# Projection and attention in one block, with values kept on chip and scores for the maximum as 64-row tiles of two heads

### What does this kernel compute?

```python
def _L0_attn_ref(x, w_q, w_k, w_v, w_o):          # x: (4, 512, 256)
    q = (x @ w_q.T).reshape(B, S, 16, 16)         # k and v in the same way
    ...
    scores = jnp.einsum('bqhd,bkhd->bhqk', q, k) * 16 ** -0.5
    weights = jax.nn.softmax(scores, axis=-1)
    out = jnp.einsum('bhqk,bkhd->bqhd', weights, v)
    return out.reshape(B, S, 256) @ w_o.T
```

### What was edited?

`project` goes into `attend`'s block, on the same semaphores, buffers of scores and queue. V stays on chip for all four sequences (`V`, 4 sequences by 16 heads) and is neither stored nor loaded. `hi` and `lo` have one buffer instead of two, and each of their four quarters is stored by itself. The loads of step 0 are issued after the stores of the second sequence.

Even heads now stand in partitions 0 to 63 and odd heads in 64 to 127. A score product for the maximum takes 64 partitions instead of 96, and the two of a pair stand in different halves of the array; the second product takes all 128. In the other half of a head's Q stand the negated maxima (or zeros), against one row of ones in K. ScalarE writes them for the even heads and VectorE for the odd ones, straight from the transposed tile; the DMA of the maxima and the one of zeros go. The loads of Q and K are ten pieces per step instead of five, each of two heads. TensorE's loop over the steps is unrolled.

```diff
-def project(nc, xt, wq, wk, wv, kaux, Q, K, zero, fill, qd, kd, vd):
...
-        V = sb("a_v", [P, RING, TT, HG * 2 * DH])
-        mrow = sb("a_mrow", [HG, RING, S])
-        mx = sb("a_mx", [P, RING, TT, HG])
+        V = sb("a_v", [P, B, TT, HEADS * 2 * DH])
+        mx = sb("a_mx", [P, RING, TT, P])
...
+        hi = sb("a_hi", [P, NP, S], F32R)
+        xT = E[:, 0:B * DC].rearrange("p (b c) s -> p b c s", b=B)
+        Wq, Wk, Wv = (E[:, B * DC + n].rearrange("p (c d) -> p c d", c=DC) for n in range(3))
+        lo = E[:, NE - NP:NE].bitcast(F32R)
...
+            def store_parts(b):
+                for n in range(NP):
+                    to = (qd, kd)[n // 2].rearrange("(b j g) s e h q -> b j s g (e h) q", b=B, j=2)[b, n % 2]
+                    for part, (src, done) in enumerate(((hi, hi_done), (lo, lo_done))):
+                        sp.wait_ge(done, NP * b + n + 1)
+                        sp.dma_start(to[part],
+                                     src[:, n].bitcast(F32)).then_inc(part_stored[n], 16)
             def load(at):
+                if at.fixed and at.n % NG == 0 and at.n < RING + 1:
+                    for n in range(NP):
+                        sp.wait_ge(part_stored[n], 16 * 2 * (1 if at.n == 0 else B))
                 if not at.first(RING):
-                    sp.wait_ge(weighed, TT * (at.n - (RING - 1)))
...
+                    sp.wait_ge(rescored, NE * (at.n - (RING - 1)))
+                rows = lambda a, s0, s1, u: a[bass.ds(at.n, 1), s0:s1, :, u::2].rearrange("a s e h q -> (a s e) h q")
+                here = group_in[at.slot]
+                for u in range(2):
+                    at0 = HALF * u
+                    Qf, Kf = Q[:, at.slot, u::2].bitcast(F32), K[:, at.slot, u::2].bitcast(F32)
+                    sp.dma_start(Qf[at0:at0 + 2 * DH], rows(qd, 0, 2, u)).then_inc(here, 16)
+                    sp.dma_start(Qf[at0 + 2 * DH:at0 + 3 * DH], rows(qd, 1, 2, u)).then_inc(here, 16)
+                    sp.dma_start(Qf[at0 + 3 * DH:at0 + 4 * DH], rows(qd, 0, 1, u)).then_inc(here, 16)
+                    sp.dma_start(Kf[at0:at0 + 2 * DH], rows(kd, 0, 2, u)).then_inc(here, 16)
+                    sp.dma_start(Kf[at0 + 2 * DH:at0 + 4 * DH], rows(kd, 0, 2, u)).then_inc(here, 16)
+            for b in range(B):
+                store_parts(b)
+                if b == 1:
+                    load(At(0, 0, RING))
...
-                if at.back(1).within(STEPS):
-                    sp.wait_ge(negated, at.n)
-                    slot = at.back(1).slot
-                    sp.dma_start(Q[KP:KP + HG, slot].bitcast(F32),
-                                 repeated(mrow[:, slot], 1, HG)).then_inc(max_in[slot], 16)
...
             def score(at, i):
...
-                for h in range(2):
-                    hh = 2 * pair + h
-                    last = nc.tensor.matmul(psS[:, pair, h], Q[0:KR, at.slot, hh, qt * P:(qt + 1) * P],
-                                            K[0:KR, at.slot, hh], start=True, stop=True)
+                for u in range(2):
+                    hh = 2 * pair + u
+                    last = nc.tensor.matmul(psS[:, pair, 1 - u], Q[main(u), at.slot, hh, qt * P:(qt + 1) * P],
+                                            K[main(u), at.slot, hh], start=True, stop=True)
...
-                    last = nc.tensor.transpose(psO[0:HG, qt * P:(qt + 1) * P], mx[:, at.slot, qt], ident[:])
+                    last = nc.tensor.transpose(psO[:, qt * P:(qt + 1) * P], mx[:, at.slot, qt], ident[:])
...
-                    nc.tensor.matmul(psT[:, i % NT], K[0:KR, at.slot, i % HG, kt * P:(kt + 1) * P],
-                                     Q[0:KR, at.slot, i % HG], start=True, stop=True).then_inc(rescored, 1)
+                    nc.tensor.matmul(psT[:, i % NT], K[:, at.slot, i % HG, kt * P:(kt + 1) * P],
+                                     Q[:, at.slot, i % HG], start=True, stop=True).then_inc(rescored, 1)
...
                 if finishing:
-                    pe.wait_ge(max_in[f.slot], 16 * f.uses())
+                    pe.wait_ge(shifted0, f.n + 1)
+                    pe.wait_ge(shifted1, f.n + 1)
...
-            def negate(at):
+            def shift(at):
                 act.wait_ge(turned, at.n + 1)
-                nc.scalar.activation(mrow[:, at.slot], psO[0:HG], ACT.Copy, scale=-1.0).then_inc(negated, 1)
+                nc.scalar.activation(Q[main(1), at.slot, 0::2], repeated(psO[main(1)], 1, 2), ACT.Copy,
+                                     scale=-1.0).then_inc(shifted0, 1)
...
+            def shift(at):                                    # VectorE
+                dve.wait_ge(turned, at.n + 1)
+                nc.vector.tensor_scalar(Q[main(0), at.slot, 1::2], repeated(psO[main(0)], 1, 2), -1.0, None,
+                                        ALU.mult).then_inc(shifted1, 1)
...
-                        nc.vector.tensor_reduce(mx[:, at.slot, qt, 2 * pair:2 * pair + 2], psS[:, pair], AX,
+                        nc.vector.tensor_reduce(mx[:, at.slot, qt, 2 * DH * pair::HALF], psS[:, pair], AX,
                                                 ALU.max).then_inc(maxed, 1)
```

More of the change, by code:

```diff
@@ L67 @@
 RING = 4
-KP = 4 * DH
-KR = 96
+HALF = P // 2
 def repeated(ap, at, count):
@@ L241, in run_steps, with attend @@
         step(At(0, n, ring))
-def attend(nc, ident_d, Q, K, zero, qd, kd, vd, od, fill, pool, pool_filled, prefetch):
+def attend(nc, xt, wq, wk, wv, ident_d, Q, K, qd, kd, od, fill, pool, pool_filled, prefetch):
     NE = TT * HG
@@ L251, in attend @@
     TILE_PAIRS = TT * HG // 2
+    NP = 4
+    main = lambda u: slice(HALF * u, HALF * (u + 1))
     with ExitStack() as ctx:
@@ L264, in attend @@
         const_in = sem("a_const_in")
+        x_in = [sem(f"a_x_in{b}") for b in range(B)]
+        w_in = [sem(f"a_w_in_{n}") for n in "qkv"]
+        v_ones, mx_zero, fill_zero, shift_zero, shift_one = (
+            sem(f"a_{n}") for n in ("v_ones", "mx_zero", "fill_zero", "shift_zero", "shift_one"))
+        qk_made, v_made, hi_done, lo_done, v_done = (
+            sem(f"a_{n}") for n in ("qk_made", "v_made", "hi_done", "lo_done", "v_done"))
+        part_stored = [sem(f"a_part_stored{n}") for n in range(NP)]
         group_in = [sem(f"a_group_in{r}") for r in range(RING)]
-        max_in = [sem(f"a_max_in{r}") for r in range(RING)]
-        scored, maxed, turned, negated = sem("a_scored"), sem("a_maxed"), sem("a_turned"), sem("a_negated")
+        scored, maxed, turned, shifted0, shifted1 = (
+            sem(f"a_{n}") for n in ("scored", "maxed", "turned", "shifted0", "shifted1"))
         rescored, expd, weighed = sem("a_rescored"), sem("a_expd"), sem("a_weighed")
@@ L270, in attend @@
         inverted = sem("a_inverted")
-        LOADS = 7
-        run = lambda eng, step: run_steps(eng, step, RING, RING, (STEPS - RING) // RING - 1, STEPS + 3)
+        LOADS = 10
+        LAST = STEPS + 3
+        run = lambda eng, step: run_steps(eng, step, RING, RING, (STEPS - RING) // RING - 1, LAST)
         block = ctx.enter_context(nc.Block())
@@ L276, in _ @@
         def _(sp):
-            sp.dma_start(ident[:], ident_d).then_inc(const_in, 16)
+            sp.dma_start(Wq, wq).then_inc(w_in[0], 16)
+            sp.dma_start(xT[:, 0], xt[0]).then_inc(x_in[0], 16)
+            sp.dma_start(Wk, wk).then_inc(w_in[1], 16)
+            sp.dma_start(Wv, wv).then_inc(w_in[2], 16)
+            for b in range(1, B):
+                sp.dma_start(xT[:, b], xt[b]).then_inc(x_in[b], 16)
+            sp.dma_start(ident[:], ident_d).then_inc(const_in, 16)
+            def store_parts(b):
[5 more added lines that the diff above has]
+                                     src[:, n].bitcast(F32)).then_inc(part_stored[n], 16)
@@ L279, in load @@
             def load(at):
+                if at.fixed and at.n % NG == 0 and at.n < RING + 1:
+                    for n in range(NP):
+                        sp.wait_ge(part_stored[n], 16 * 2 * (1 if at.n == 0 else B))
                 if not at.first(RING):
-                    sp.wait_ge(weighed, TT * (at.n - (RING - 1)))
-                rows = lambda a, s0, s1: a[bass.ds(at.n, 1), s0:s1].rearrange("a s e h q -> (a s e) h q")
-                Qf, Kf, here = Q[:, at.slot].bitcast(F32), K[:, at.slot].bitcast(F32), group_in[at.slot]
@@ L285, in load @@
-                sp.dma_start(Qf[0:2 * DH], rows(qd, 0, 2)).then_inc(here, 16)
-                sp.dma_start(Qf[2 * DH:3 * DH], rows(qd, 1, 2)).then_inc(here, 16)
-                sp.dma_start(Qf[3 * DH:KP], rows(qd, 0, 1)).then_inc(here, 16)
-                sp.dma_start(Kf[0:2 * DH], rows(kd, 0, 2)).then_inc(here, 16)
-                sp.dma_start(Kf[2 * DH:KP], rows(kd, 0, 2)).then_inc(here, 16)
-                sp.dma_start(Qf[KP:KP + HG], zero[:]).then_inc(here, 16)
-                sp.dma_start(V[:, at.slot], vd[bass.ds(at.n, 1)].rearrange("a p t e -> (a p) t e")).then_inc(here, 16)
@@ L293, in _ @@
-            load(At(0, 0, RING))
+                    sp.wait_ge(rescored, NE * (at.n - (RING - 1)))
```

(145 more changed lines are left out.)

### What did one profiled run look like?

How to read it: one execution, slowest core, us unless ns; L and a number is a source line. 1 busy time by engine, 2 the same in 40 slices (tenths; PEclk the granted TensorE clock), 3 DMA queues, 4 the chain that set the end, 5 groups by cost and what they waited for, 6 DMA issues and landing times. The chain is left out here.

```text
span 1109.6 us, 17283 instructions
## 1 busy us (share of the span) xinstructions
PE 839.9 (76%) x4098; PEld 576.7 (52%) x4098; DVE 527.8 (48%) x1271; ACT 430.6 (39%) x946; POOL 389.9 (35%) x391
## 2 busy tenths in 40 slices
PE   8717898899899488897977300798889899985491
PEld 4404353454343347474745200687778787874371
DVE  1116655755660324686776640343433334332297
ACT  3402464565566133334251000365555454543011
POOL 5000000000000000037273775377777777777100
PEclk9955989989999689898989655799999999998596
DMA  7999999999986101134131353899999999993591
GB/s 219 262 181 339 297 286 337 300 307 347 322 303 240 62 22 55 39 104 152 64 125 53 128 188 136 265 355 353 347 319 340 330 315 329 321 313 127 203 420 59
DMA packets 116952, 256.88 MB, mean 232 GB/s; under 512 B 28562, under 2 KB 57146, under 8 KB 108496
## 3 DMA queue, kind: packets, MB, share of 16 engines
q1 hardware_dynamic: 96560, 219.08, 61.0%
q0 software_dynamic: 18240, 35.22, 8.7%
q10 hardware_dynamic: 2112, 2.10, 0.5%
HBM read 141.58 MB, written 129.89 MB: 245 GB/s over the span
## 5 line engine op out<-in xcount | busy, mean ns | idle before, releaser
L1458 POOL DMA_INDIRECT contributions<-e_y,e_dest x252 | 245.3, 973 | 102.2 <-issue 57.0
L448 DVE TENSOR_REDUCE a_mx<-a_psS 128x2 f32<-128x1024 f32 x128 | 152.2, 1220 | 128.8 <-PE a_psS L333 127.6
L1590 POOL DMA_INDIRECT row_pool<-rows,places x128 | 128.6, 1005 | 193.2 <-issue 158.5
L1424 DVE COPY e_xt<-e_psx 128x256 f32<-128x256 f32 (+1 forms) x196 | 96.4, 500 | 183.8 <-PE e_psx L1367 177.5
L1378 PE MATMUL e_psg<-e_xt,e_w 128*128 128x128 f32 (+1 forms) x784 | 149.1, 314 | 41.0 <-DVE e_xt L1424 26.6
L425 ACT ACTIVATE a_e<-a_psT 128x512 f32<-128x512 f32 x256 | 132.2, 600 | 108.6 <-PE a_psT L355 108.4
L1445 ACT ACTIVATE e_y<-e_psy,e_weight 128x256 f32<-128x256 f32 x252 | 113.5, 473 | 104.3 <-DVE e_dest L1416 59.1
L1387 PE MATMUL e_psy<-e_w,e_g 128*128 128x256 f32 x504 | 146.2, 391 | 0.0
L1378 PEld LDWEIGHTS e_psg<-e_xt,e_w 128*128 128x128 f32 x784 | 114.8, 196 | 49.7 <-DVE e_xt L1424 28.5
L1367 PE MATMUL e_psx<-c_ident,e_x 128*128 128x128 f32 x504 | 89.9, 280 | 45.1 <-DMA e_x<-row_pool 45.1
L355 PE MATMUL a_psT<-a_q,a_k 96*128 96x512 f32 x256 | 104.9, 486 | 25.2 <-DMA a_q<-a_mrow 19.0
(11 more groups left out here) (217 smaller groups left out, 942.0 us busy)
## 6 DMA issues: line engine op xcount, KB each, us to landing
row_pool<-fill SPq DMA_DIRECT2D x32, 1820.0 KB, 11.9
e_w<-w SPq DMA_DIRECT2D x196, 256.0 KB
e_x<-row_pool SPq DMA_DIRECT2D x140, 140.0 KB
c_c<-contributions SPq DMA_DIRECT2D x16, 1024.0 KB, 14.2
e_x<-row_pool SPq DMA_DIRECT2D x56, 280.0 KB, 4.5
a_k<-k_parts SPq DMA_DIRECT2D x32, 256.0 KB
v_heads<-p_v SPq DMA_DIRECT2D x4, 1024.0 KB, 7.0
a_q<-q_parts SPq DMA_DIRECT2D x16, 256.0 KB
```

The source lines that it names most:

```text
L448: nc.vector.tensor_reduce(mx[:, at.slot, qt, 2 * pair:2 * pair + 2], psS[:, pair], AX, ALU.max).then_inc(maxed, 1)
L1424: nc.vector.tensor_copy(XT[:, at.k % 2, 0:n], psX[:, at.k % 2, 0:n]).then_inc(xt_done, 1)
L1458: nc.gpsimd.indirect_dma_start(out=contrib, out_offset=bass.IndirectOffsetOnAxis(ap=dest[:, page(f) + k:page(f) + k + 1], axis=0), in_=Y[: ...
L1590: nc.gpsimd.indirect_dma_start(out=pool, out_offset=bass.IndirectOffsetOnAxis(ap=place[:, b % 2, t, k:k + 1], axis=0), in_=rows[:, b % 2, ...
```

### What were the times without the change?

| what | before |
|---|---|
| median of 3 runs | 1116.59 us (1113.62 to 1123.57) |
| the profiled execution: its time, its span | 1111.46 us, 1109.6 us |
| first score product of the attention begins | 77.77 us |
| granted TensorE clock, mean of the span | 0.868 |
| bytes moved from 0 to 360 us | 103.74 MB |

### What did the forecast say?

The prediction took the DMA engines to set the attention step. An earlier first score (29 us) plus fewer bytes over 16 steps (16 us) gave 45 us less: 1072 us, between 1048 and 1097 us.

### What happened to the run time?

Change in run time: +7.0%.

The change made the kernel slower: 1194.28 us (median of 10 runs, 1191.09 to 1202.83) against 1117.85 us before, a ratio of 1.070 with an interval of 1.066 to 1.074. The ratios here leave out runs of a kernel that took over 1.5% longer than its fastest, so they differ slightly from the quotients of the medians. The profiled execution has a span of 1194.1 us against 1109.6 us.

The account below looks back on a forecast made before the run.

Parts of the forecast that it names:

- the first term: Gap between projection and attention: without V's stores and with step 0's loads earlier, first score near 48 us, 29 us less.
- The strongest way to a slower kernel: Attention steps: shorter Q and K load pieces cost 4 us more each, 64 us lost, near 1150 us; slower by over 1%: 0.05.
- The second term: Attention steps: DMA sets the step; 320 of 5112 KB less is 6%, about 1 us per step, 16 us over 16 steps.
- The score products: TensorE in the attention: pairs in separate array halves should halve 96.0 us; most of 67 us with maxima waits not counted.
- the costs on the other engines per step: Attention steps: VectorE gains about 1.2 us, ScalarE half a us; at some 12 us each they stay below the DMA.
- the stages behind the attention: Everything after the attention: should stay as it is.

### Why was the prediction wrong?

It forecast 1072 us, a gain of 45 us; measured were 1194.28 us, 7.0% slower than before.

**The main cause: the stores of the parts of Q and K kept only about two of the sixteen DMA engines busy.** The new target of a store has a dimension of size two outermost, where the old one had 64. A store of 256 KB took 5.0 us instead of about 1.1, the DMA share was 0.13 at 51 to 52 GB/s, and the 32 stores filled the first 166 us. The projection and the loads of step 1 (the second of the 16 steps) wait for them, so step 1 began at 183.5 us instead of 88.0. Two runs show that this is the cause. With only the stores cut into halves of 64 rows each, the changed kernel took 1085.58 us, 0.974 of before (0.964 to 0.984). With only this shape of store put into the kernel before, that took 1243.47 us instead of 1116.3.

**The step that failed** is the first term, "first score near 48 us instead of 77.8: 29 us less". It took the bytes of V's stores out and left the remaining stores at their old rate, though the diff gives them a new shape. With the stores put right, step 0 began at 53.3 us, 24.5 us earlier than before, and step 1 at 67.9 us, 20.1 us earlier: the mechanism of the term holds then, and its size was somewhat too large. Step 0 then follows the projection without a wait, as was expected of its early loads and of V on chip; what each of the two gives was not tried.

**The strongest way to a slower kernel**, which was to end near 1150 us, was sought in the loads of Q and K, whose pieces got shorter. It had the right direction and the wrong transfers: from 240 to 400 us no engine of the changed kernel waits for a load.

**The second term**, that the DMA engines set the step and 6% fewer bytes give 1 us per step (16 us in all), named the wrong mechanism. The mean of twelve steps in the middle did fall by 1 us in the profiled execution, from 16.5 to 15.5 us; that the number fits is luck. With the stores put right and the fill moved out of the steps as well, so that the DMA share fell from 1.03 to 0.3, the step stayed at 15.39 us. A DMA share of 1.0 was read as the limit, while the order of the engines was it: TensorE is busy 14.0 of 15.4 us and waits for ScalarE and VectorE in between. In the kernel before, the same move cut the step from 16.5 us in the mean to 14.65 us. There the transfers did count: about half of the difference was TensorE's wait for late maxima, whose DMA stood in the same queue as the fill. Most of the rest were stretches of a lower clock, whose cause is not shown. The engines' writes of the maxima take the late maxima away, but at full clock the new order is 0.75 us longer than the old one without that wait.

**The score products** were to halve their 96.0 us; they went to 69.5 us, and in a step at full clock from 5.3 to 4.0 us. TensorE's busy time per step fell by only 0.2 us, from 14.2 to 14.0, since its instructions overlap, and its waits for the other engines rose by 1.0 us. That most of this saving would not count was right, for a reason other than the one given.

**Right** were the costs on the other engines per step (VectorE's write of the maxima 1.2 us, ScalarE's 0.43 us more) and that the stages behind the attention stay (748.4 and 751.3 us).

**Open** is in part why the changed kernel with its stores put right gained about 30 us (1085.58 us) and not 45. Step 1 began 20.1 us earlier where the forecast had 29. From there to the end of the attention its one profile has 267.5 us against 273.2, a gain of 5.7 us where the forecast had 16. Six of 13 of its steps had a mean granted clock of 0.90 and took 16.8 to 17.0 us instead of 15.4, about 9 us together. The changed kernel as it was, with the same fill, had one such step in eleven. Why the clock fell in those was not settled.

### What carries over to other kernels?

When a change rewrites the access pattern of a transfer, look at the outermost dimension of both sides before counting its bytes: the same 256 KB took 1.2 us with 64 rows outermost and 5.0 us with two. The marks of it in this profile were a steady DMA share of about two sixteenths (0.13) and a queue that took 5 us per store. And a DMA share of 1.0 proves no limit by itself: ask which engine waits for a transfer, or move the transfers away and see whether the step gets shorter.

### What did the runs show of the hardware?

The stores with an outermost dimension of two moved 51 to 52 GB/s, so about 26 GB/s per engine if two engines carry them. Nothing behind them in the queue used the other fourteen: the share stayed at 0.13 while several such stores were in flight. ScalarE waited until 32.6 us for a store issued at 14.33 us, and by then three more had been issued. With this shape of store in the kernel before, the first three stores of V, whose outermost dimension is 128, pass in between on the same queue, and the rate is 218 to 256 GB/s in their slices.

In some steps TensorE's granted clock fell from 1.0 to 0.5 (2.4 to 1.2 GHz) for a few us in the middle of its work. In the step from 192.73 to 209.70 us of the changed kernel with its stores put right TensorE was busy 2.00 of 2.27 us up to 195 us, the clock was 0.50 from 195 to 197 us with TensorE busy all the time, and the step took 1.57 us more. With the fill moved out of the steps as well, no step in the middle showed this, nor did any in the kernel before without its fill. One run of each is too little to name the transfers as its cause, and the changed kernel as it was ran eight steps in a row at a clock of 1.00 with a DMA share of 0.98 to 1.04.
